# A two-layer graph attention kernel: one weight copy reordered on ScalarE, two products moved between GpSimd and VectorE

### What is the reference?

```python
def attention(v, adj, a1, a2, slope):          # v is x in layer 0, x @ W in layer 1
    e = (v @ a1)[:, None] + (v @ a2)[None, :]  # 4096 x 4096
    e = leaky_relu(e, slope)                   # 0.01 in layer 0, 0.2 in layer 1
    e = where(adj > 0, e, -9e15)
    return softmax(e, axis=1) @ v
x = layernorm(x + attention(x, adj, ...))
x = layernorm(x + elu(attention(x @ W, adj, ...)))
```

### Which lines change?

In layer 0's first supertile, ScalarE's copy for group 7 (`keep_parts(0, 7)`) comes after the first comparison of the second supertile and no longer before it. In layer 1's first supertile, GpSimd's product for group 6 waits until VectorE's division and residual of the epilogue are done (four operations before its end), and the product for group 7 is made by VectorE, just before it weighs that group, in place of GpSimd.

```diff
@@ gpsimd, change_layers
                 add_values(NQ - 2)
+                pool.wait_ge(pdone[0], EPI[0] * NQ - 4)
                 multiply(pool, nc.gpsimd, 1, 6)
                 pool.wait_ge(pdone[0], EPI[0] * NQ - 3)
                 nc.gpsimd.tensor_tensor(rstd, var, mhalf, ALU.pow).then_inc(pdone[0], 1)
-                multiply(pool, nc.gpsimd, 1, 7)
@@ scalar, body
                             keep_parts(0, k - 1)
-                        if k == KB - 1:
-                            keep_parts(0, k)
                         if k == 6:
                             exps_of_s(0, 0, 2)
+                    if layer == 0 and is_second(q) and k == 0:
+                        keep_parts(0, KB - 1)
@@ vector, change_layers
                 for k in range(KB):
                     if k == 7:
+                        multiply(dve, nc.vector, 1, 7)
                         weigh(1, 7)
```

### What does the profiler show before the change?

The page is one execution under the profiler, slowest core; times in us unless marked ns, Lnnn a source line. Parts: engine busy times, 40 slices in busy tenths (PEclk is TensorE's granted clock), DMA queues, the critical chain, the costliest instruction groups (busy, mean ns, idle before and its releaser), DMA issues.

```text
span 440.6 us, 11844 instructions
## 1 busy us (share of the span) xinstructions
PE 408.1 (93%) x4484; PEld 399.5 (91%) x4484; DVE 382.2 (87%) x682; ACT 382.9 (87%) x590; POOL 254.4 (58%) x293
## 2 busy tenths in 40 slices
PE   1599999999999999999999998999999999999980
PEld 1488889999999999999998898999999999999980
DVE  3789898899898998999889988679999999999963
ACT  3879796988969799779998989999999999999930
POOL 5523174572756637388294125659696969696831
PEclk9999999999999999999999999999999999999995
DMA  5999889989998999979510000000000000000000
GB/s 115 96 107 104 74 72 90 87 77 87 84 95 72 90 85 77 98 63 95 56 75 13 2 25 2 1 25 1 27 1 25 0 25 0 24 1 26 1 25 16
DMA packets 22766, 22.48 MB, mean 51 GB/s; under 512 B 1344, under 2 KB 22464, under 8 KB 22720
## 3 DMA queue, kind: packets, MB, share of 16 engines
q0 software_dynamic: 17424, 16.78, 44.3%
q1 hardware_dynamic: 4208, 4.05, 2.8%
q10 hardware_dynamic: 1088, 1.05, 0.7%
HBM read 69.30 MB, written 2.10 MB: 162 GB/s over the span
## 4 chain that ended last, share of the span: by engine, by line
PE 74%; DVE 12%; issue 5%; DMA 5%; POOL 1%; ACT 1%; DVEq 0%; POOLq 0%
PE acc L1222 66%; PE tb L1146 5%; DMA enc<-in_adj 3%; DVE neg L831 3%; DVE pos L842 2%; DMA mask_t<-in_x 1%; PE srcb L1156 1%; DVE mask_t L757 1%; DVE mask_t L814 1%; DVE split L814 1%; DVE wmov L820 1%; DVE scr L857 1%; ACT neg L670 1%; PE pg L1190 1%; DVE enc L814 1%
## 5 line engine op out<-in xcount | busy, mean ns | idle before, releaser
L1222 PE MATMUL acc<-wmov,pos 128*128 128x195 bf16 x2016 | 358.8, 249 | 5.0 <-DVE pos L842 3.8
L670 ACT ACTIVATE neg<-srcb,dcol 128x512 int8<-128x512 f32 x512 | 357.9, 988 | 3.4 <-PE acc L1222 3.2
L1222 PE MATMUL acc<-wmov,neg 128*128 128x195 bf16 x2016 | 358.9, 249 | 0.0
L1222 PEld LDWEIGHTS acc<-wmov,pos 128*128 128x128 fp8e4 x2016 | 199.1, 99 | 9.1 <-DVE pos L842 7.1
L1222 PEld LDWEIGHTS acc<-wmov,neg 128*128 128x128 fp8e4 x2016 | 198.1, 98 | 2.4 <-issue 1.3
L842 DVE TENSOR_TENSOR pos<-neg,mask_t 128x1024 uint16<-128x1024 uint16 x128 | 103.5, 809 | 14.1 <-PE acc L1222 0.9
L831 DVE TENSOR_TENSOR neg<-neg,mask_t 128x1024 uint16<-128x1024 uint16 x128 | 103.7, 811 | 11.6 <-ACT neg L670 9.1
L490 POOL DMA_DIRECT2D enc<-in_adj x31 | 24.7, 799 | 66.3 <-PE tb L1146 33.8
L757 DVE TENSOR_SCALAR mask_t<-tb 128x512 uint32<-128x512 uint32 (+1 forms) x64 | 43.9, 686 | 8.2 <-PE tb L1146 7.4
L1146 PE MATMUL tb<-ident,enc 128*128 128x128 f32 x256 | 39.8, 279 | 3.8 <-DMA enc<-in_adj 3.8
L742 DVE SCALAR_TENSOR_TENSOR odd<-mask_t,odd 128x1024 uint32<-128x1024 uint32 x32 | 38.8, 1212 | 0.0
(11 more groups left out here) (138 smaller groups left out, 297.8 us busy)
## 6 DMA issues: line engine op xcount, KB each, us to landing
enc<-in_adj POOLq DMA_DIRECT2D x31, 512.0 KB, 8.7
mask_t<-in_x ACTq DMA_DIRECT2D x4, 256.0 KB, 6.1
x_rows<-xout SPq DMA_DIRECT2D x8, 128.0 KB, 3.2
resid<-x_rows SPq DMA_DIRECT2D x8, 128.0 KB, 2.1
out<-xout SPq DMA_DIRECT2D x8, 128.0 KB, 1.7
wmov<-mask_t SPq DMA_DIRECT2D x2, 390.0 KB, 3.6
enc<-in_adj POOLq DMA_DIRECT2D x2, 256.0 KB, 8.7
resid<-in_a SPq DMA_DIRECT2D x1, 64.0 KB, 4.6
```

The source lines that it names most:

```text
L670: ins = nc.scalar.activation(neg[:, k % SR, :, b], srcb[:, q % 2, :], ACT.Sign, bias=dcol[:, layer, c:c + 1])
L1222: ins = nc.tensor.matmul(acc[t][:, side * WC:(side + 1) * WC], m[:, t * P:(t + 1) * P, b], wmov[:, c, side * WC:(side + 1) * WC], start=fi ...
```

### What were the times without the change?

| | us |
|---|---|
| time, median of 3 runs (lowest to highest) | 439.06 (438.39 to 439.65) |
| the profiled execution's own time | 442.47 |
| its span in the profile | 440.6 |
| busy in the span: TensorE products | 408.1 (93%) |
| VectorE | 382.2 (87%) |
| ScalarE | 382.9 (87%) |
| GpSimd | 254.4 (58%) |

### Faster or slower?

The kernel needs nearly the same time, 0.46% less.

| | before | with the change |
|---|---|---|
| time, median of 8 runs each, us | 438.99 | 437.23 |
| lowest to highest, us | 438.39 to 440.63 | 436.70 to 437.87 |
| the profiled execution's own time, us | 442.47 | 437.87 |

The ratio is 0.9954 with a 95% interval of 0.9940 to 0.9969: 1.76 us by the medians, faster.

The account below looks back on a forecast made before the run. TensorE, 93% busy, was taken as the bound, with time to win only where it waits: 439.06 less 1.1 us (layer 0) and 0.9 us (layer 1) gave 437.06, predicted as 437.1 us, between 436.1 and 438.6.

Parts of the forecast that it names:

- The copy behind the comparison gives TensorE back its two waits there, 0.31 and 0.83 us: After layer 0's first supertile: the comparison fills ScalarE's 2.27 us idle time, and TensorE wins 1.1 us.
- The addition took 1.18 us because GpSimd's product ran beside it: Layer 1's first supertile: with group 6's product moved, VectorE's addition falls towards its neighbour's 0.42 us, 0.76 us back.
- the statistics will not suffer: Layer 1's first supertile: group 6's product can run beside VectorE's statistics, since these read one tensor.
- the way in which the prediction saw the time ending on the other side: Statistics collide with the product, GpSimd's power comes late, the closing multiplication waits, both gains are eaten: 439.9 us; slower 0.05.
- Group 7's product as VectorE's own operation gives 0.5 us: Layer 1's first supertile: a VectorE product of about 0.70 us replaces its wait of 1.28 us, 0.5 us back.
- Of 1.26 us at the change of layers only 0.9 will come through: Layer 1's first supertile: VectorE gains 1.26 us, but ScalarE's and TensorE's work for group 7's factors may limit it to 0.9.
- the first place: After layer 0's first supertile, where ScalarE's copy moves behind the next comparison: 1.1 us won on TensorE.
- the third term: Layer 1's first supertile: group 7's product as VectorE's own operation, 0.5 us back.

### Why was the prediction right, and where one term was not?

The kernel went from 438.99 to 437.23 us; 437.1 was predicted. The main cause is that TensorE waits less for VectorE at two places where VectorE itself had been held up: 1.1 us behind layer 0's first supertile, from moving ScalarE's copy, and about 0.7 us under the first supertile of layer 1, where the layers change, from moving group 6's product away from an addition. The third part of the change, group 7's product on VectorE, brought nothing.

- *The copy behind the comparison gives TensorE back its two waits there, 0.31 and 0.83 us.* Right in mechanism and size. In the trace ScalarE had sat idle 2.27 us ahead of the copy; with the comparison in that time the copy still ended 0.67 us before VectorE's mask of the step. With the copy moved alone the kernel took 437.99 us against 438.88, and the stretch around it was 1.11 us shorter. TensorE has no room to lose it later: between 62 and 228 us it does not stop in either trace. That the sum of the two waits fits is in part luck: one of 0.30 us was left, but the profile counts a wait from the modelled end of the matmul before, and from start to start the breaks were longer, 0.56 and 1.09 us.

- *The addition took 1.18 us because GpSimd's product ran beside it, and the statistics will not suffer.* Right. With the product moved alone the addition took 0.43 us and 0.72 us were kept to the end. With the product put beside a multiplication of two tensors, that multiplication took 1.32 us in place of 0.42 and 0.80 us went back. Beside the statistics, which read one tensor, nothing grew (0.61 us before, 0.60 us after), so the way in which the prediction saw the time ending on the other side did not come about. The Trainium skill, SBUF — State Buffer, section "SBUF: two separate sides", says that VectorE work with two inputs in SBUF and GpSimd work that reads SBUF take turns, whoever starts first holding the other off entirely. The trace of that multiplication nearly agrees: the product started at 246.51 us and took 1.07 us, the multiplication started 0.04 us after it and ended 0.29 us after the product did, where alone it takes 0.42 us. Another pair in the changed kernel, told in the last section, did not behave so.

- *Group 7's product as VectorE's own operation gives 0.5 us.* This is the term that failed. The operation took the 0.70 us foreseen, and TensorE's last step of that supertile came 0.40 us sooner when it was the only change. But that kernel took 439.17 us against 438.88, and its trace had lost 0.49 us again by the end of the layer. The prediction priced the work that moved and not what came with it. The product brings five waits into VectorE's program, and with them VectorE stands still for 0.46 us, three times, and 0.23 us once, later in the layer, at places that the change does not touch. The kernel before, given the same five waits and a copy of one column, has the same four gaps; the changed kernel without four of the waits has none of them, and from the change of layers to the ending it keeps 0.84 us where the changed kernel keeps 0.58.

- *Of 1.26 us at the change of layers only 0.9 will come through.* Near up to TensorE's last step of that supertile (1.06 us) and too large at the end (0.58 us). The reason given, that ScalarE's and TensorE's own work would not move up as far, covers the first shortfall at most: the two parts, done alone, gave 0.72 and 0.40 us there, 1.12 us. The prediction then took what TensorE gains for kept, because it never pauses later. But VectorE's masks came only just in time, in the kernel before 0.16 us ahead of the last step of the fourth supertile. Without four of the waits, and so without gaps, 1.12 us were won and 0.28 of them lost again at such a step; with the gaps 1.06 us were won and 0.48 lost. That the total still came out at 437.23 us owes something to chance: the first place gave all it could and the third term nothing.

The Trainium skill, Runtime: NRT & Kernel Launch, section "Instruction fetch mechanics", says that an engine's instructions are brought in blocks by transfers of their own and that passing from block to block is mostly hidden. The profile shows such transfers on a queue of their own (18 of together 0.15 MB, some 8 KB each). In the changed kernel one begins about 0.6 us after each of the three gaps of 0.46 us. In the kernel before, without a gap, it comes 1.2 us after the same `pos` has started (second and fourth supertile), so such a transfer by itself need not bring a gap. That the gaps are passages from block to block was not shown: what the engine did in them no record tells, and the gap of 0.23 us has no such transfer near it. What was shown is that they come and go with waits that stand up to 140 us ahead of them in VectorE's program.

A kernel with the copy and group 6's product moved and group 7's left on GpSimd was not tried; by the stretches of the two parts done alone (1.11 and 0.72 us, 1.83 us, where the whole change won 1.64) it should take as long as the changed kernel or a little less.

### What carries over to other kernels?

Price a move by the wait that ends last in its stretch on the engine that bounds the kernel, and look at what shares the time with it: here a GpSimd product of two tensors cost nothing beside VectorE's statistics, which read one tensor, and 0.76 to 0.90 us beside VectorE work that reads two. An engine that never pauses may still have another just behind it: look at how long before each step its inputs were ready, since a gain is kept only as far as they move up too. When operations or waits are added to an engine that is nearly always busy, compare that engine's idle times far behind the change, at steps that were not touched. Where a gain is smaller than the spread of the times, measure stretches between the same operations in two traces, and begin behind the start-up, which alone differed by 2.8 us here.

### What did the runs show of the hardware that was not expected?

- Five more waits and a copy of 0.15 us in VectorE's program opened gaps of 0.46, 0.46, 0.23 and 0.46 us, up to 140 us later, two of them inside a loop of the program. With the product in place of the copy and four of the waits left out there were none.
- GpSimd's power on 128x4 elements ran from 250.58 to 251.83 us in the changed kernel, and VectorE's AND of two tensors beside it, from 250.88 us, took its usual 0.69 us: unlike the product, it held nothing off.
